# Two-layer graph kernel: the early rows' first pieces, the sigmoid, two additions and the first turning placed elsewhere

### What is the reference?

```python
h = relu(layernorm(x))
# layer 0
x_norm = layernorm(h, g_in, b_in)
gate   = gumbel_hard_gate(x_norm @ Wn + bn)                 # 0 or 1 for each node
view2  = (adj * gate[:, None] * gate[None, :]) @ x_norm
fg     = sigmoid(concat([x_norm, view2]) @ Wg + bg)
fused  = fg * (x_norm @ W1 + b1) + (1 - fg) * (view2 @ W2 + b2)
x      = x + layernorm(fused + h, g_out, b_out)
# layer 1
h = relu(layernorm(x))
H = h @ W.T + b;  s = H @ a_s;  r = H @ a_r
e = leaky_relu(adj * s + adj * r.T, 0.2)
x = x + softmax(where(adj > 0, e, -9e15), axis=1) @ H
```

### What does the change do?

The two early rows' first pieces (`early_piece(…, 0, 0, 0, HALF, …)`) are computed between the epilogue of their group and its `heads`, and their masks right behind ScalarE's exponential of the group. The sigmoid is exp(-ln(1 + exp(-x))) on ScalarE, in place of an addition and four reciprocals on VectorE. The residual h is added to view 2 and b_out to x_in, before the fusion, in place of two additions behind it. In the first pair of the row stage, TensorE turns the first block before it opens the bank, and ScalarE evacuates it before `relus`. The table of parts becomes a plain sequence in the same order.

```diff
--- before.py
+++ after.py
@@ -271,11 +271,11 @@
         acc_copied = sem("acc_copied")
         epi_vec = Steps(sem("epi_vec"), [
             *(f"gpre{t}" for t in range(GT)), *(f"view2_{t}" for t in range(GT)),
-            "gap", "one_plus", *(f"sigmoid{t}" for t in range(GT)), "mixed", "fused", "resid",
-            *ln_vector_steps("out"), "normed", "scaled", "shifted", "x_mid",
+            "gap", "v2_h", "x_b", "mixed", "fused",
+            *ln_vector_steps("out"), "normed", "scaled", "x_mid",
             *ln_vector_steps("next"), "h1"])
         heads_vec = Steps(sem("heads_vec"), ["H", "H3", "s", "s3", "s08", "s02"])
-        epi_act = Steps(sem("epi_act"), ["exp", *ln_scalar_steps("out"), *ln_scalar_steps("next"), "h1T", "r_row"])
+        epi_act = Steps(sem("epi_act"), ["exp", "log_one_plus", "sigmoid", *ln_scalar_steps("out"), *ln_scalar_steps("next"), "h1T", "r_row"])
         mix_pe = Steps(sem("mix_pe"), ["mix01", "mix23"])
         heads_pe = Steps(sem("heads_pe"), ["turn", "r_row", "H"])
         carry_loaded = sem("carry_loaded")
@@ -525,6 +525,10 @@
             def epi_exp(g):
                 act.wait_ge(epi_vec.sem, epi_vec.at(g, f"gpre{GT - 1}"))
                 act.activation(fg, fg, ACT.Exp, scale=-1.0).then_inc(epi_act.sem, 1)
+                act.wait_ge(epi_act.sem, epi_act.at(g, "exp"))
+                act.activation(fg, fg, ACT.Ln, bias=ones[:]).then_inc(epi_act.sem, 1)
+                act.wait_ge(epi_act.sem, epi_act.at(g, "log_one_plus"))
+                act.activation(fg, fg, ACT.Exp, scale=-1.0).then_inc(epi_act.sem, 1)
 
             def epi_turn(g):
                 act.wait_ge(heads_pe.sem, heads_pe.at(g, "turn"))
@@ -553,6 +557,8 @@
 
             def epilogue(g):
                 epi_exp(g)
+                if g in (NG - 4, NG - 3):
+                    masks(0, g - (NG - 4))
                 if g == NG - 2:
                     masks(0, 2)
                     masks(0, 3)
@@ -580,8 +586,6 @@
                     for c in range(2):
                         act.activation(r_parts[64 * c:64 * c + 64, :], r_row[64 * c:64 * c + 64, c * HALF:c * HALF + LW],
                                        ACT.Copy, scale=SLOPE).then_inc(r_hi_ready, 1)
-                if NG - 4 <= g < NG - 2:
-                    masks(0, g - (NG - 4))
             copy_acc(NG - 1)
 
 
@@ -637,9 +641,12 @@
                 exps(i, h - 3, fresh)
                 if v:
                     evacuate1(q, v - 1, first)
+                if first and v == 0:
+                    evacuate1(q, v, first)
                 if leads:
                     relus(i, h + 1)
-                evacuate1(q, v, first)
+                if not (first and v == 0):
+                    evacuate1(q, v, first)
                 if leads == 2:
                     masks(i, h + 2)
                 evacuate1(q, v + 1, first)
@@ -846,11 +853,13 @@
                 for v in range(VU):
                     n = 4 * q + 5 + v // 3
                     more = not last or n < 2 * NT
-                    if v % 3 == 0 and more:
+                    if v % 3 == 0 and more and not (first and v == 0):
                         open_leaky(n)
                     if v == 0 and not first:
                         gather1(q - 1, 1 - qs, VU - 1)
                     turn1(q, qs, v, first)
+                    if first and v == 0:
+                        open_leaky(n)
                     if v >= 1:
                         gather1(q, qs, v - 1)
                     if v % 3 == 0 and more:
@@ -1059,27 +1068,21 @@
                 def gap():
                     done(f"view2_{GT - 1}")
                     vec.tensor_tensor(tiles(dlt), v1, tiles(v2), ALU.subtract).then_inc(es.sem, 1)
-                    vec.wait_ge(epi_act.sem, epi_act.at(g, "exp"))
-                    vec.tensor_scalar(fg, fg, 1.0, None, ALU.add).then_inc(es.sem, 1)
-
-                def sigmoid(t):
-                    done("one_plus")
-                    part = fg[:, t * P:(t + 1) * P]
-                    vec.reciprocal(part, part).then_inc(es.sem, 1)
+
+                def add_known():
+
+                    done("gap")
+                    vec.tensor_tensor(tiles(v2), tiles(v2), hres, ALU.add).then_inc(es.sem, 1)
+                    vec.tensor_tensor(tiles(x_in), tiles(x_in), per_column(ROW["b_out"], GT), ALU.add).then_inc(es.sem, 1)
 
                 def fuse():
-                    done(f"sigmoid{GT - 1}")
+                    vec.wait_ge(epi_act.sem, epi_act.at(g, "sigmoid"))
                     vec.tensor_tensor(dlt, dlt, fg, ALU.mult).then_inc(es.sem, 1)
                     done("mixed")
-
                     vec.tensor_tensor(y, v2, dlt, ALU.add).then_inc(es.sem, 1)
 
-                def resid():
+                def center_out():
                     done("fused")
-                    vec.tensor_tensor(tiles(y), tiles(y), hres, ALU.add).then_inc(es.sem, 1)
-
-                def center_out():
-                    done("resid")
                     ln_stats(es, g, "out", tiles(y), estat, GT)
 
                 def normalise(t, dst):
@@ -1098,11 +1101,9 @@
                 def scale_out():
                     done("normed")
                     vec.tensor_tensor(tiles(y), tiles(y), per_column(ROW["g_out"], GT), ALU.mult).then_inc(es.sem, 1)
+
+                def to_x_mid():
                     done("scaled")
-                    vec.tensor_tensor(tiles(y), tiles(y), per_column(ROW["b_out"], GT), ALU.add).then_inc(es.sem, 1)
-
-                def to_x_mid():
-                    done("shifted")
                     vec.tensor_tensor(y, y, x_in, ALU.add).then_inc(es.sem, 1)
 
                 def center_next():
@@ -1118,11 +1119,7 @@
                         op = normalise(t, tiles(h1))
                     op.then_inc(es.sem, 1)
 
-                return {2: [gate_pre], 3: [view2], 4: [gap],
-                        5: [lambda: sigmoid(0)], 6: [lambda: sigmoid(1)], 7: [lambda: sigmoid(2)],
-                        8: [lambda: sigmoid(3)], 9: [fuse], 10: [resid], 11: [center_out],
-                        13: [norm_out], 14: [scale_out], 15: [to_x_mid], 16: [center_next],
-                        18: [norm_next]}
+                return (gate_pre, view2, gap, add_known, fuse, center_out, norm_out, scale_out, to_x_mid, center_next, norm_next)
 
             def heads(g):
 
@@ -1165,9 +1162,10 @@
                 if v == 0:
                     keep_products()
             for g in range(NG - 1):
-                for parts in epi_parts(g).values():
-                    for part in parts:
-                        part()
+                for part in epi_parts(g):
+                    part()
+                if g in (NG - 4, NG - 3):
+                    early_piece(g - NG + 4, 0, 0, 0, HALF, g - NG + 4).then_inc(half_max, 1)
                 if g == NG - 2:
                     vec.wait_ge(epi_act.sem, epi_act.at(NG - 3, "r_row"))
                     for s in range(EARLY):
@@ -1179,8 +1177,6 @@
                         vec.wait_ge(r_hi_ready, c + 1)
                         vec.scalar_tensor_tensor(r_parts[here, :], r_row[here, c * HALF:c * HALF + LW], SLOPE,
                                                  r_parts[here, :].bitcast(F32), ALU.mult, ALU.subtract).then_inc(r_lo_ready, 1)
-                if g in (NG - 4, NG - 3):
-                    early_piece(g - NG + 4, 0, 0, 0, HALF, g - NG + 4).then_inc(half_max, 1)
 
 
             def score_product(i, h):
@@ -1255,9 +1251,8 @@
                     row_max(i, h)
 
 
-            for parts in epi_parts(NG - 1).values():
-                for part in parts:
-                    part()
+            for part in epi_parts(NG - 1):
+                part()
             vec.wait_ge(epi_act.sem, epi_act.at(NG - 2, "r_row"))
             for s in range(EARLY):
                 early_piece(s, 1, 3, *KNOWN, 2 * EARLY + s)
```

### What does the profiler show before the change?

How to read it: one execution, slowest core, us unless ns; L and a number is a source line. 1 busy time by engine, 2 the same in 40 slices (tenths; PEclk the granted TensorE clock), 3 DMA queues, 4 the chain that set the end, 5 groups by cost and what they waited for, 6 DMA issues and landing times.

```text
span 1583.9 us, 19954 instructions
## 1 busy us (share of the span) xinstructions
PE 1473.1 (93%) x6685; PEld 1044.8 (66%) x6685; DVE 1248.9 (79%) x1829; ACT 951.4 (60%) x1009; POOL 322.7 (20%) x125
## 2 busy tenths in 40 slices
PE   5999999999999786599999999999999999999998
PEld 3555544444444343487878787888888877888887
DVE  5666454544542669999999999999999999999990
ACT  3333100000000222688989898998899899999985
POOL 0000000000000000134333343333333433333410
PEclk9999999999999999699999999999999999999999
DMA  7999888888899778144545454444454545554510
GB/s 251 305 302 299 304 310 310 306 313 304 313 339 391 277 250 296 47 163 167 169 168 179 169 184 166 166 166 166 166 168 167 177 171 179 171 175 168 172 34 11
DMA packets 113614, 338.10 MB, mean 213 GB/s; under 512 B 8864, under 2 KB 58016, under 8 KB 95136
## 3 DMA queue, kind: packets, MB, share of 16 engines
q1 hardware_dynamic: 81888, 312.36, 56.6%
q10 hardware_dynamic: 31680, 25.17, 4.8%
HBM read 321.77 MB, written 15.73 MB: 213 GB/s over the span
## 4 chain that ended last, share of the span: by engine, by line
DVE 45%; PE 25%; issue 24%; DMA 2%; ACT 2%; DVEq 1%; ACTq 0%; POOLq 0%; POOL 0%; SPq 0%
PE psum L724 19%; DVE stage L1220 9%; DVE early L1220 8%; DVE stage L1208 6%; DVE early L1208 6%; DMA scratch<-in_x_dram 2%; DVE moments L880 1%; PE psum L835 1%; DVE stage L1205 1%; DVE scratch L1068 1%; ACT scratch L489 1%; DVE early L1205 1%; DVE scratch L1025 1%; PE psum L737 1%; DVE early L1148 1%
## 5 line engine op out<-in xcount | busy, mean ns | idle before, releaser
L835 PE MATMUL psum<-probT,feats 128*128 128x256 f32 x2304 | 553.6, 383 | 32.5 <-ACT probT L614 31.9
L724 PE MATMUL psum<-ring_mem,gated 128*128 128x512 f32 x1152 | 510.9, 596 | 0.9 <-DVE gated L1015 0.9
L835 PEld LDWEIGHTS psum<-probT,feats 128*128 128x128 f32 x2304 | 416.5, 190 | 94.7 <-ACT probT L614 46.6
L724 PEld LDWEIGHTS psum<-ring_mem,gated 128*128 128x128 f32 x1152 | 217.8, 192 | 249.0 <-issue 245.7
L428 POOL TENSOR_SCALAR mask<-stage 128x1024 uint8<-128x1024 f32 x46 | 159.0, 3457 | 850.9 <-DVE maxes L1155 649.7
L614 ACT ACTIVATE probT<-psum 128x1024 f32<-128x1024 f32 x288 | 297.4, 1033 | 53.9 <-PE psum L826 53.9
L428 POOL TENSOR_SCALAR mask<-early 128x1024 uint8<-128x1024 f32 x44 | 138.2, 3141 | 215.8 <-DMA early<-in_adj_dram 165.8
L605 ACT ACTIVATE early<-early,negmax 128x3072 f32<-128x3072 f32 x48 | 137.8, 2870 | 27.4 <-DVE negmax L1233 24.5
L826 PE MATMUL psum<-ident,early 128*128 128x128 f32 x1152 | 151.3, 274 | 2.0 <-ACT early L605 1.9
L826 PE MATMUL psum<-ident,stage 128*128 128x128 f32 x1152 | 150.2, 273 | 2.4 <-ACT stage L605 2.2
L826 PEld LDWEIGHTS psum<-ident,early 128*128 128x128 f32 x1152 | 133.7, 141 | 26.0 <-issue 6.3
(11 more groups left out here) (120 smaller groups left out, 1434.5 us busy)
## 6 DMA issues: line engine op xcount, KB each, us to landing
ring_mem<-in_adj_cols_dram SPq DMA_DIRECT2D x144, 1024.0 KB, 5.9
early<-in_adj_dram SPq DMA_DIRECT2D x72, 768.0 KB, 5.6
stage<-in_adj_dram SPq DMA_DIRECT2D x72, 768.0 KB, 5.6
early<-in_adj_dram SPq DMA_DIRECT2D x72, 256.0 KB, 3.1
stage<-in_adj_dram SPq DMA_DIRECT2D x72, 256.0 KB, 3.1
scratch<-carry ACTq DMA_DIRECT2D x12, 768.0 KB, 7.8
carry<-scratch ACTq DMA_DIRECT2D x12, 512.0 KB, 8.1
scratch<-in_x_dram SPq DMA_DIRECT2D x12, 256.0 KB, 8.6
```

Source lines behind the costliest of these rows:

```text
L724: mm = pe.matmul(acc0[g % 3], gated[:, c * CB + j, :], slot0[:, j, :], start=c == 0 and j == 0, stop=c == NC - 1 and j == CB - 1)
L835: mm = pe.matmul(acc1[qs], feats[:, blk, :], probT[v % 2][:, j * 2 * P:(j + 1) * 2 * P], start=blk == 0, stop=blk == NT - 1)
```

### What were the times without the change?

| | before |
|---|---|
| median of three runs | 1580.77 us |
| the profiled execution's own time | 1585.73 us |
| its span | 1583.9 us |
| busy: PE (TensorE matmul) | 1473.1 us (93%) |
| busy: DVE (VectorE) | 1248.9 us (79%) |
| busy: ACT (ScalarE) | 951.4 us (60%) |
| busy: POOL (GpSimd) | 322.7 us (20%) |
| mean granted TensorE clock | 0.986 of full |

### Faster or slower?

Change in run time: -1.3%.

| | before | changed |
|---|---|---|
| median | 1580.65 us (1578.54 to 1582.93, 4 runs) | 1560.74 us (1560.57 to 1561.12, 4 runs) |
| the profiled execution's time | 1585.73 us | 1560.66 us |
| its span | 1583.9 us | 1558.9 us |
| mean granted TensorE clock | 0.986 | 0.991 |

The ratio is 0.9874, 95% interval 0.9857 to 0.9891. The change saves 19.9 us. Two things stand out beside that: the changed kernel's runs lie within 0.6 us of each other where those of before lie 4.4 us apart, and the profiled execution of before took 5.1 us more than the median of its runs, so that the two spans differ by 25.0 us. On two other occasions the kernel before had medians of 1582.84 and 1582.82 us (8 and 7 runs, 1575.39 to 1585.02 in all), so that the change is worth 19.9 us beside its own runs of before and some 22 beside those.

What follows compares the result with a forecast made beforehand. TensorE's fixed order and VectorE's epilogues bound the part changed, VectorE the row stage. The last epilogue, starting 12.1 us sooner and 3.8 us shorter, begins an equally long row stage 15.9 us earlier: 1565.2 us, range 1560.0 to 1572.5.

Steps and rivals of the forecast that it cites:

- What bounds the end of layer 0: Neither engine by itself: TensorE's fixed order has each turning 24.20 us behind the mix; VectorE's 19.3 us epilogue fits if prompt.
- Moving the two pieces takes them out of the chain: Early rows' first pieces, moved into VectorE's waits: in g = 9 a 4.22 us stop and about 2.5 us low clock go.
- 3.8 us for each epilogue: Sigmoid on ScalarE takes an addition (0.42 us) and reciprocals (3.39 us) from VectorE in each epilogue.
- In g = 8 TensorE stops 3.9 us less: Group g = 8, starting on a late load at 504.62: TensorE's stop shortens by 3.9 us.
- side case: The load of g = 8, issued earlier, gives 3 us more.
- The case beside it: The loads of g = 9 land late, as that of g = 8 did, and take back some 5 us.
- 12.1 us sooner: Start of the last epilogue, no longer queued behind VectorE; it is also 3.8 us shorter.
- 15.9 us earlier: Start of the row stage, after the last epilogue starts 12.1 us sooner and is 3.8 us shorter.
- It keeps its length: The row stage, VectorE's throughout (790.12 of 800 us busy), takes as long as before.
- The new order of the first turning "nothing": Row stage: turning the first block ahead of the bank changes only TensorE's order while VectorE is busy; no gain or loss.
- strongest case against itself: Row stage: first block's new order drifts, costing each of 24 pairs over 1 us, ending near 1590 us; chance of slower 0.02.
- hold its logarithm about 1.5 us, inside TensorE's slack: In g = 10 ScalarE's two masks delay its logarithm about 1.5 us, which TensorE's slack absorbs.

### Why the prediction came out right, and which of its steps did not

The kernel took 1560.74 us where 1565.2 had been predicted, inside the range (1560.0 to 1572.5) but 0.7 us from its lower end, 19.9 us saved where 15.6 were expected. The main cause of the 19.9 us is the sigmoid's move from VectorE to ScalarE: with that move alone the kernel before took 1562.96 us, beside 1582.82 without it on the same occasion (ratio 0.9878; the whole change 0.9874), and all the rest of the change is worth the 2.2 us from there to 1560.74. As the kernel before had medians from 1580.65 to 1582.84 us, the sigmoid alone is worth 17.7 to 19.9 us. The gains of the parts can't be added up: with the sigmoid put back the rest of the change still brought 1582.84 us down to 1571.56, and both parts remove the same stop of TensorE, that of g = 9. The sigmoid's move shortens every epilogue by about 4 us, and that is worth far more than 4 us because three waits hang on it: the load and the stop of g = 8, the stop of g = 9, and the start of the row stage behind the last epilogue.

**What bounds the end of layer 0: right.** The prediction said that TensorE, in its fixed order, stops at a group's turning when VectorE's epilogue began late. All TensorE's waits for VectorE at the turnings came to 18.7 us before (8.1, 4.2, 0.2 and 6.2) and to 5.5 us after, that of the last group, which stays. The low clock behind the stops went too: in the slices from 520 to 540 and from 560 to 580 us the granted clock was 0.83 of full before, a mean over stretches at the two levels, 1.2 and 2.4 GHz, and 1.00 after, 2.4 GHz throughout.

**"Moving the two pieces takes them out of the chain": they left it, but that step had the wrong weight.** The prediction gave the stop of g = 9 (4.22 us, and 2.5 us of low clock) to the new place of the two early rows' first pieces. With the pieces and their masks put back and all else changed, the kernel took 1561.41 us, 0.7 us more with ranges that overlap, and the stop was 0.21 us. The epilogue of g = 9 then began 8.8 us later, at 537.05, and still ended when TensorE came to its turning. With the sigmoid put back instead and the pieces in their new place, that turning had no stop either. So two parts of the change remove the same stop, and either is nearly enough. The prediction laid the stop to one of them and added the other's 3.8 us of each epilogue on top; the total was sound there, the division was not. From mix to mix, g = 9 took 45.3 us before and 38.3 after, 7.0 us less where 6.7 were predicted.

**3.8 us for each epilogue: right.** The epilogue of g = 8 took 19.4 us before (504.62 to 523.97) and 15.4 after (497.04 to 512.40), 4.0 us less. Two more ScalarE calls, of 0.72 and 0.63 us, behind the exponential (0.63 us) that stood there before, take the place of 0.42 and 3.39 us on VectorE. A reciprocal of 128 columns takes 0.85 us, an addition over 512 columns 0.69. The Trainium skill, VectorE: DVE Perf Modes, section "First, the fixed hardware budget", says that VectorE's reciprocal is an iterative division with a repeat count of 8; these durations agree in direction, 4.9 times the addition for the same 512 columns. The two moved additions stayed two additions, which the prediction put at nothing, but they fill the wait for the sigmoid: in the kernel that moved the sigmoid alone VectorE waited 0.42 us for it in each late epilogue, and the stop of g = 9 was 0.83 us. They were not put back by themselves; from the last epilogue's 0.42 us and the 0.62 us between that stop and the 0.21 us with the additions moved, they are worth about 1 us, an estimate.

**"In g = 8 TensorE stops 3.9 us less": this is the term that was mis-sized.** It lost the whole stop of 8.09 us and 1.9 us of low clock behind it, and the mix of g = 9 came 10.3 us sooner. The prediction held the epilogue's start at 504.62, since it waits for a load. But ScalarE issues that load near the end of the epilogue of the group before (behind the statistics of its second layer norm), so a shorter epilogue issues it sooner: the part that landed last, x, at 467.12 instead of 471.56. It landed in 29.9 us instead of 33.0, and the epilogue began at 497.04. The prediction had this as a side case, the load of g = 8 issued earlier and 3 us more gained by it. It came true with 6.4 us (10.3 where 3.9 stood): 4.4 us of earlier issue and 3.1 of faster landing, whose cause was not tested. The case beside it, that the loads of g = 9 land late and take back some 5 us, did not: VectorE waited 1.39 us for them and TensorE didn't stop. The issue on ScalarE's queue, and of the two traces' DMA view for 466 to 498 us the totals and the load (count, KB, us to landing), before and after:

```profile
471.56 0.84 ACTq L513 DMA_DIRECT2D scratch<-in_x_dram  x1
...
DMA packets 3236, 12.52 MB, mean 391 GB/s; under 512 B 236, under 2 KB 1690, under 8 KB 2203
...
scratch<-in_x_dram ACTq DMA_DIRECT2D x1, 256.0 KB, 33.0
```

```profile
467.12 0.76 ACTq L513 DMA_DIRECT2D scratch<-in_x_dram  x1
...
DMA packets 3403, 12.94 MB, mean 404 GB/s; under 512 B 254, under 2 KB 1790, under 8 KB 2328
...
scratch<-in_x_dram ACTq DMA_DIRECT2D x1, 256.0 KB, 29.9
```

Three runs show that this load is a cause of its own. In the kernel before with the early rows' loads begun six chunks later, the epilogue of g = 8 began at 493.05, its stop was gone, and the median fell by 7.4 us, from 1582.84 to 1575.43. With the sigmoid put back in the changed kernel, the start went back to 503.99 and TensorE stopped 6.58 us (in an execution of 1576.23 us), and the kernel's median was 1571.56 us, 10.8 more. With later loads as well it took 1566.60 us. So of those 10.8 us 5.0 go with the loads' place; of the other 5.8 the last epilogue's own length is 3.8 and a longer row stage 1.3 to 1.5. The times are uneven only where this load is late and the epilogue long: runs lay 5.3 us apart before (9.6 on another occasion) and 1.5 with the later loads, 7.5 with the sigmoid put back and 1.6 with both, and within 0.9 in every kernel with the sigmoid on ScalarE. That it is the stop of g = 8 which varies from run to run is inferred from these spreads, as each kernel has the trace of one execution. The DMA queues shared about 400 GB/s there. The Trainium skill, DMA: Bandwidth & Descriptors, section "Issuing engines are not separate DMA queues", says that transfers issued by SyncE and ScalarE run on the same 16 engines and interleave; the traces agree, the load of 256 KB taking some 30 us beside the chunks and the early rows on the other queue.

**The last epilogue "12.1 us sooner", the row stage "15.9 us earlier": 19.8 and 23.6 us by the traces.** Of the 7.7 us of difference 6.4 are the term above (10.3 us in g = 8 where 3.9 stood). The sum is also loose by itself: its terms for the end of the last chunk add up to 10.6 us where it went on with "about 10" (17.7 measured), and 15.9 us off 1580.77 would be 1564.9, not 1565.2. In the medians only 4.3 us of the miss show, because the trace that the sum was read from is of an execution of 1585.73 us, where the median is 1580.65, and a sum that starts from the median can't give back what that execution lost beyond it. The spans fell by 25.0 us, of which 5.1 are that execution's distance from its median; that the forecast lies within the range owes something to this luck, one error against another.

**"It keeps its length": 1.5 us off.** The row stage, from VectorE's first product to its last maximum, took 886.9 us before and 885.4 after. It was 885.3 to 885.4 in each of the four kernels with the sigmoid on ScalarE and 886.7 to 886.9 in each of the four with it on VectorE, wherever the pieces stood and whatever the order of the first turning. In all eight the program of the row stage is the same on VectorE. Its short waits without a releaser in the trace, ahead of the leaky step of the early slots, were 5.3 us (10 times) in the one set and 7.6 us (20 times) in the other. So the 1.5 us go with the sigmoid's move; what makes these waits was not tested.

**The new order of the first turning "nothing": right.** With the old order put back alone the kernel took 1560.92 us. The prediction's strongest case against itself, that the new order drifts through the row stage and costs over 1 us in each of the 24 pairs, did not come: the row stage took 885.4 us with either order.

**ScalarE's two masks "hold its logarithm about 1.5 us, inside TensorE's slack": right**; in g = 10 VectorE waited 2.16 us for it instead of 0.68, and TensorE's turning of that group had no wait.

### What carries over to other kernels?

Where two engines hold each other at fixed places, ask what each part of a change does once the others are in: here the shorter epilogue alone took 17.7 to 19.9 us off, and the move of the pieces, which by the rows of before seemed to carry much of the gain, is worth at most 0.7 us beside it. A start that waits for a load is not fixed: look up who issues the load and behind what, since whatever shortens that work moves the landing too. When the profiled execution lies above the median, find the stop that varies from run to run before adding its length to a sum.

### What did the runs show of the hardware beyond this?

A load of 256 KB, issued behind one of 768 KB on the same queue, took 29.4 to 33.0 us to land while the core's queues moved 391 to 405 GB/s (g = 8 in six traces with the early rows' loads at their old place), and 21.3 and 20.8 us, at 373 and 369 GB/s, in the two with those loads begun six chunks later. Eight matmuls behind a stop of 4.2 us took 5.79 and 6.04 us, behind one of 6.6 us 5.71 and behind one of 8.1 us 5.00, against 3.60 without a stop: after the shorter idle time the low clock cost no less.
